# Orders of every engine written out as a table of ticks, and 16 matmuls of zeros instead of 185, in a six-layer decoder

## The chip, the cores and the metric

The kernel runs on the eight cores of one Trainium2 chip. Each core takes an eighth of the batch, 16 sequences of 64 tokens (1024 tokens of 128 features), and the cores do not speak to each other. The metric is the device time in microseconds (us) of the slowest core. TensorE is called PE here (its weight loads PEld), VectorE DVE, ScalarE ACT, GpSimd POOL, SyncE SP.

## The reference

Six layers follow each other; every one adds its result to x, and works on a layer norm of x.

```python
x = x + _L0_attn_ref(_layernorm(x), ...)              # linear attention, 16 heads of 8, rotary angles, relu
x = x + _L0_xattn_ref(_layernorm(x), ctx, ctx, ...)   # mLSTM cell, 8 heads of 16: gates, two scans, decay matrix
x = x + _L0_ffn_ref(_layernorm(x), ...)               # 8 experts, the best 2, and 2 shared ones, silu
x = x + _L1_attn_ref(_layernorm(x), ...)              # causal softmax attention, 16 heads of 8
x = x + _L1_xattn_ref(_layernorm(x), ctx, ctx, ...)   # softmax attention over the context
x = x + _L1_ffn_ref(_layernorm(x), ...)               # 20 linear experts, the best 2, gates by a small network
```

## The kernel before, in words

A core holds its x in SBUF as 8 tiles of 128 tokens. All stages go by groups of two tiles (TG = 2), so there are four groups, j = 0 to 3. The stages are `linear_attention` (la), `mlstm` (ml), `router` r0 with `silu_experts` (se), `softmax_attentions` (at, groups 0 to 3 causal, 4 to 7 over the context), and `router` r1 with `linear_experts` (le).

The order of work is the same loop on every engine: for each tick t, each stage in turn is asked what it does on this engine at t minus its start. What is due at a tick follows from rules: a stage issues group j at `EVERY * j + lag`, with a lag for each step (`NORM, PROJECT, ROPE, ... = 1, 2, 3, ...`). Every engine then runs its own instructions strictly in that order; semaphores hold an instruction until its data is there. An instruction that waits holds everything behind it on its engine.

The steps that the prediction speaks of, with lines of this kernel:

- `Idle.work` (line 62) issues matmuls of a 128x128 tile of zeros on 512 columns of bf16. They compute nothing that is used. 16 stand at the start, and others stand before waits of all stages, 185 in all.
- `mlstm`: a group is four rows (sequences). Before its rows, its gates are made: two matmuls to 8 heads x 256 tokens (565, 566), logs on ACT, six DVE operations on 8 partitions x 256 (640 to 660, with two scans), sixteen and sixteen mask products of POOL (449, 459), eight and eight of ACT (482, 502). Then each row has a matmul of scores (530), one of log decays on 40 partitions (531), a causal mask (532), an exponential of 128x256 on ACT (474), a product on DVE (607), and four small matmuls of values (546). Rows use four PSUM banks in turn, so several rows are under way at once.
- `silu_experts`: 32 units, each with two matmuls up (918), one that spreads the router's weights (941), one down (948), a silu and two DVE products (969, 975).
- `softmax_attentions`: 32 halves, each with scores on 32 rows and 64 columns of the array (1197), a maximum and a subtraction on DVE (1311, 1315), an exponential on ACT (1135), four transposes on PE (1178), a copy on ACT (1140), and values (1249). Each group also has transposes (1207, 1212), projections (1221 to 1236) and the output product (1258, 1265).
- `linear_experts`: 5 matmuls of 128x512 a tile (1413). For three of them DVE multiplies by the gates (1469), for two ACT does (1401, by 128 columns). POOL adds the five products (1436 to 1450), and DVE folds the sum and adds it to x (1484 to 1493).

```python
start[se] = start[ml] + 18
start[at] = start[se] + 34
start[r1] = start[at] + at.added(0)
start[le] = start[at] + at.ticks
```

## Time and profile before

| what | value |
|---|---|
| median of 3 runs | 327.43 us (325.15 to 328.0) |
| time of the profiled execution | 321.96 us |
| its span on the slowest core (core 4) | 319.2 us |
| spans of the eight cores | 316.1 to 319.2 us |
| DMA traffic of a core, loads and stores | 9.02 MB |

The span runs from the first to the last instruction of a core; the time of an execution also holds what lies around it, 2.8 us here. The profiled execution is 1.7% under the median of the runs. A matmul of fp32 leaves two records in the trace and one of bf16 leaves one; the counts (x8) of the trace are records, those of the order are matmuls. A program's lines are those of the kernel above; "busy" is the time in which an engine had an instruction under way, and the granted clock is the share of TensorE's full 2.4 GHz that it was given, 1.0 or 0.5 (1.2 GHz).

### The profile page before, as it was taken

How to read it: one execution, taken by the hardware profiler on the slowest of the kernel's cores; microseconds unless marked ns; L12 is line 12 of the kernel's file. 1: busy time of each engine (PE TensorE's matmuls, PEld its weight loads, DVE VectorE, ACT ScalarE, POOL GpSimd, SP SyncE). 2: the span in 40 equal slices, each digit the busy share in tenths (PEclk: the TensorE clock that was granted, in tenths of full speed). 3: DMA queues.
4: the chain of work that ended last, by engine and by line, in shares of the span. 5: the costliest groups of instructions: out<-in, count | busy, mean ns of one | idle time of the engine just before them, and what ended most of it. 6: DMA issues, size and time to landing. Idle time of an engine off the chain costs nothing.

```text
span 319.2 us, 5975 instructions; the slowest of 8 cores (316.1 to 319.2 us)
## 1 busy us (share of the span) xinstructions
PE 288.9 (90%) x2045; PEld 179.1 (56%) x2045; DVE 228.3 (72%) x644; ACT 166.0 (52%) x418; POOL 104.9 (33%) x148
## 2 busy tenths in 40 slices
PE   8697899999869899998988999999999999989691
PEld 3364445656647688774555667766756454434230
DVE  2577646794898756868779576487587359899966
ACT  3347546443276533323474675889757373638150
POOL 7444256734032000224404120222100073757460
PEclk9999999999979999999999999999998799999967
DMA  7995000000000000000000000000000000000000
GB/s 183 275 361 203 1 3 0 2 0 1 2 0 0 4 0 0 2 0 1 2 0 2 2 1 2 3 0 2 3 2 2 0 3 0 0 16 1 16 2 33
DMA packets 2290, 9.02 MB, mean 28 GB/s; under 512 B 260, under 2 KB 1284, under 8 KB 1836
## 3 DMA queue, kind: packets, MB, share of 16 engines
q1 hardware_dynamic: 1972, 7.98, 7.7%
q10 hardware_dynamic: 288, 0.66, 0.9%
q8 instruction: 16, 0.26, 0.4%
q14 instruction: 14, 0.11, 0.1%
HBM read 8.12 MB, written 0.52 MB: 27 GB/s over the span
## 4 chain that ended last, share of the span: by engine, by line
PE 56%; DVE 25%; DMA 6%; issue 6%; ACT 5%; SPq 1%; DVEq 0%; ACTq 0%
PE psum L62 8%; PE psum L918 7%; PE psum L1413 7%; DMA pack_late<-in_late 6%; PE psum L1249 4%; PE psum L1197 3%; PE psum L948 3%; PE psum L531 3%; PE psum L546 3%; PE psum L1178 2%; DVE at_nm L1311 2%; PE psum L530 2%; DVE le_prod L1469 2%; DVE r_pre L807 2%; DVE at_prob L1315 2%
## 5 line engine op out<-in xcount | busy, mean ns | idle before, releaser
L62 PE MATMUL psum<-idle_zeros 128*128 128x512 bf16 x185 | 55.8, 401 | 9.6 <-DVE se_rest L978 2.5
L1413 PE MATMUL psum<-pack_last,r_xT 128*128 128x512 f32 x80 | 42.8, 671 | 3.3 <-DVE le_prod L1469 3.0
L918 PE MATMUL psum<-r_xT,pack_late 128*128 128x256 f32 x128 | 33.3, 384 | 0.9 <-DVE se_hid L969 0.9
L62 PEld LDWEIGHTS psum<-idle_zeros 128*128 128x128 bf16 x185 | 17.2, 102 | 28.2 <-issue 7.3
L1413 PEld LDWEIGHTS psum<-pack_last,r_xT 128*128 128x128 f32 x80 | 15.6, 211 | 19.0 <-issue 13.7
L918 PEld LDWEIGHTS psum<-r_xT,pack_late 128*128 128x128 f32 x128 | 23.6, 193 | 4.2 <-DVE se_hid L969 1.3
L1135 ACT ACTIVATE at_prob<-at_prob 128x512 f32<-128x512 f32 x32 | 20.0, 626 | 8.9 <-DVE at_prob L1315 8.6
L1401 ACT ACTIVATE le_prod<-psum,r_rw 128x128 f32<-128x128 f32 x64 | 17.9, 368 | 13.0 <-DVE r_rw L799 9.5
L1436 POOL TENSOR_TENSOR le_acc<-le_prod 128x512 f32<-128x512 f32 x8 | 10.1, 1266 | 42.7 <-ACT le_prod L1401 27.1
L1140 ACT ACTIVATE at_pT<-psum 128x512 f32<-128x512 f32 x32 | 19.0, 593 | 8.8 <-PE psum L1178 8.6
L1469 DVE TENSOR_TENSOR le_prod<-psum,r_rw 128x512 f32<-128x512 f32 x24 | 16.2, 687 | 10.1 <-PE psum L1413 9.5
L1249 PEld LDWEIGHTS psum<-at_vB,at_pT 128*64 128x64 f32 x512 | 17.9, 140 | 9.8 <-issue 8.8
L1311 DVE TENSOR_REDUCE at_nm<-psum 128x8 f32<-128x512 f32 x32 | 21.7, 678 | 2.2 <-PE psum L1197 2.2
L1315 DVE TENSOR_TENSOR at_prob<-psum,at_nm 128x512 f32<-128x512 f32 x32 | 22.1, 691 | 1.1
...
L1197 PE MATMUL psum<-at_km,at_ra 32*64 32x256 f32 x256 | 21.1, 399 | 0.3 <-DVE at_prob L1315 0.3
L1249 PE MATMUL psum<-at_vB,at_pT 128*64 128x18 f32 x512 | 21.1, 216 | 0.0
L899 ACT ACTIVATE se_act_g<-psum 128x256 f32<-128x256 f32 x32 | 12.1, 381 | 16.1 <-PE psum L918 11.1
L1089 POOL TENSOR_TENSOR at_km<-at_ra,pack_late 128x256 f32<-128x256 f32 x16 | 9.7, 627 | 31.2 <-ACT at_ra L1129 30.8
L1178 PE MATMUL psum<-pack_first,at_prob 128*128 128x128 f32 x128 | 19.7, 277 | 0.0
L948 PE MATMUL psum<-se_hw,pack_late 128*128 128x256 f32 x64 | 19.1, 380 | 0.0
L975 DVE TENSOR_TENSOR se_hw<-psum,se_hid 128x256 f32<-128x256 f32 x32 | 13.5, 420 | 7.2 <-PE psum L948 6.8
(225 smaller groups left out, 588.1 us busy)
## 6 DMA issues: line engine op xcount, KB each, us to landing
pack_late<-in_late SPq DMA_DIRECT2D x1, 2924.0 KB, 20.5
...
```

The costliest lines, as they stand in the source:

```text
L62: pe.matmul(bank.ap, self.zeros[:, :], self.zeros[:, :].unsqueeze(1).to_broadcast([P, 4, P]), start=True, stop=True)
L75: act.preload_act_table_set(name)
L918: mm = pe.matmul(bank.ap[:, TOK * half:TOK * half + TOK], w1[:, half, unit, :], xT[:, TOK * k:TOK * k + TOK], start=True, stop=True)
L948: mm = pe.matmul(out_ps, w2[:, unit, :], hw[:, n % 2, :], start=(unit == 0), stop=(unit == UNITS - 1))
L1135: act.activation(p, p, ACT.Exp, scale=SCALE).then_inc(exp_done, 1)
L1178: mm = pe.transpose(pT_b.ap[:, P * c:P * c + P], prob[:, k % 2, gr, P * pr:P * pr + P], g.ident[:, :])
L1197: mm = pe.matmul(s_b[gr].ap[SEQ * i:SEQ * i + SEQ, 0:W], ra[f, u, 0, SEQ * b:SEQ * b + SEQ], km[f, u, b, :, :], start=not causal(j), stop= ...
L1249: mm = pe.matmul(o_ps[q, k % PPG, 2 * VW * n:2 * VW * n + 2 * VW], pT[:, k % 2, half, P * c + SEQ * i:P * c + SEQ * i + SEQ], vB[:, j % VB ...
L1311: dve.tensor_reduce(nm[:, k % 2, gs, :], scores(half), AX.X, ALU.max).then_inc(nm_done, 1)
L1315: dve.tensor_tensor(prob[:, k % 2, gs, :].rearrange("p g (m k) -> p g m k", m=M), scores(half), nm[:, k % 2, gs, :].unsqueeze(3).to_broadc ...
L1413: pe.matmul(bank.ap, xT[:, P * n:P * n + P], we[:, c, :], start=True, stop=True).then_inc(e_ready, 1)
L1469: dve.tensor_tensor(prod[:, n % 2, c, :].rearrange("p (e d) -> p e d", e=C), e_b(n, c).ap.rearrange("p (e d) -> p e d", e=C), rw[:, n, C * ...
```

## The change

The rules of the order are replaced by a table, `STEPS`, that gives for each stage, engine and step the tick of each group or unit; `due` looks up what is due at a tick. The stages' starts are gone, since all ticks count from the start of the program. The table's entry `zeros` says how many matmuls of zeros stand before each step: 16 at the start, and 0 everywhere else.

Besides the order, some steps are computed in another way:

- `mlstm` works by groups of four rows instead of single rows. Its gates lie on four strips of 32 partitions, one for each row, so that the logs, scans and sums run on 128x64 instead of 8x256. The masked copies of q (sixteen POOL products) are gone: the scores are sixteen matmuls of 32 rows and 64 columns on four row strips of the array. The log decay is two sums of four matmuls of 32 rows each, on four row strips. The masked copies of k move from ACT to POOL; exponential and product are one instruction each of 128x1024 a group. The four PSUM banks now belong to one group at a time. Values alternate between the two column halves of the array. Two DMAs of constants (argL, argR) are gone.
- `softmax_attentions` issues the values of both halves of a tile pair together, and the scaling of x (two 128x128 a causal group) moves from DVE to ACT.
- `linear_experts` works by groups of two tiles. DVE multiplies and adds in one instruction of 128x128 (96 of them); the products of ACT are summed on PE by a matmul with the identity (64 of them) on top of the bias in PSUM; one DVE addition a group gives x. POOL has nothing to do there.

```diff
+STEPS = {
+    "la": {
+        "pe": {
+            "project": (1, 3, 7, 15),
...
+    "zeros": {
+        "start": (16,),
+        "la_project": (0, 0, 0, 0),
...
+ZEROS = STEPS["zeros"]
+
+def due(ticks, t):
+
+    return [n for n, at in enumerate(ticks) if at == t]
+
+def last_tick(steps):
+
+    if isinstance(steps, dict):
+        return max(last_tick(v) for v in steps.values())
+    return max(steps)
...
-        for j in group(t, PROJECT):
-            if j == 1:
-                g.idle.work(pe, qkv_b[0], 6)
+        for j in due(on_pe["project"], t):
+            g.idle.work(pe, qkv_b[0], ZEROS["la_project"][j])
...
-        for r in only(t, ROWS):
-            j, u, b, bank = r // NB, r // NB % 2, r % NB, row_b[r % BANKS]
...
-            g.idle.work(pe, bank, IDLE)
-            pe.matmul(s_ps[r % BANKS], kE[:, u, b, :, :], qG[:, u, :, SEQ * b:SEQ * b + SEQ], start=True, stop=True)
-            pe.matmul(e_ps[r % BANKS], argL[:, u, b, :, :], argR[:, u, b, :, :], start=True, stop=False)
...
+        for j in due(on_pe["scores"], t):
...
+            for b in range(NB):
+                row_b[b].claim(pe)
+            for b in range(NB):
+                for hp in range(HP):
+                    f = slice(2 * HD * hp, 2 * HD * hp + 2 * HD)
+                    pe.matmul(s_ps[hp][:, SEQ * b:SEQ * b + SEQ], kE[f, u, b, :, :], qT[f, u, SEQ * b:SEQ * b + SEQ],
+                              start=True, stop=True, tile_position=(2 * HD * hp, 0), skip_group_check=True)
...
+            pe.wait_ge(argL_done, j + 1)
+            for b in range(NB):
+                r = slice(GW * b, GW * b + GW)
+                pe.matmul(e_ps[b], argL[r, u, :, :], ones_hp[r, :, :], start=False, stop=False,
+                          tile_position=(GW * b, 0), skip_group_check=True)
+            pe.wait_ge(argR_done, j + 1)
...
+                for i in range(BPT):
+                    b = BPT * k + i
+                    mm = pe.matmul(out_ps[k][SEQ * i:SEQ * i + SEQ, 2 * VW * hp:2 * VW * hp + 2 * VW], cT[:, hp, b, :],
+                                   vB[:, u, b, hp, :, :], start=True, stop=True, tile_position=(0, SEQ * i))
...
+            act.activation(dE[:, :, :, :].rearrange("p b h s -> p b (h s)"), e_all, ACT.Exp).then_inc(exps_done, 1)
...
+            dve.tensor_tensor(cT[:, :, :, :], s_all, dE[:, :, :, :].rearrange("p b h s -> p h b s"), ALU.mult).then_inc(c_done, 1)
...
-            dve.tensor_tensor_scan(cs[:, :], keep[0:NH, 0:TOK], f_min[:, :], 0.0, ALU.mult, ALU.add).then_inc(gate_step, 1)
+            dve.tensor_tensor_scan(cs[:, :], ones[:, :], f_min[:, :], 0.0, ALU.mult, ALU.add).then_inc(gate_step, 1)
...
-        for k, half in halves(t, VALUES):
+        for k in due(on_pe["values"], t):
             j = k // PPG
-            pe.wait_ge(pT_done, 2 * k + half + 1)
+            pe.wait_ge(pT_done, 2 * k + 2)
...
+                for k in range(TG):
+                    m = TG * j + k
+                    act.activation(g.x[:, m, :], g.x[:, m, :], ACT.Identity, bias=base[:, 1, k:k + 1],
+                                   scale=base[:, 0, k:k + 1]).then_inc(base_done, 1)
...
+        for n in due(on_pe["sums"], t):
+            j, i = n // NA, n % NA
+            for q in range(TG):
+                pe.wait_ge(act_prod, n * TG + q + 1)
+                for e in range(C):
+                    mm = pe.matmul(y_ps[:, q, :], g.ident[:, :], prod[:, j % 2, q, i, D * e:D * e + D],
+                                   start=False, stop=(i == NA - 1 and e == C - 1), skip_group_check=True)
...
-            pool.tensor_tensor(sum_, p[:, 0, :], p[:, 1, :], ALU.add).then_inc(acc_done, 4 if n == LAST else 1)
...
-                dve.tensor_tensor(prod[:, n % 2, c, :].rearrange("p (e d) -> p e d", e=C),
...
+            for e in range(C):
+                for q in range(TG):
+                    if e == 0:
+                        dve.wait_ge(dve_ready, n * TG + q + 1)
+                    if i or e:
+                        dve.wait_ge(acc_step, steps_before(j, i) + TG * e + q + 1 - TG)
+                    dve.scalar_tensor_tensor(out=acc[:, j % 2, q, :], in0=by_dve(j, i, q).ap[:, D * e:D * e + D],
...
-                sp.dma_start(g.argL[:, :, :, :, :], w["argL"]).then_inc(g.args_in, 16)
-                sp.dma_start(g.argR[:, :, :, :, :], w["argR"]).then_inc(g.args_in, 16)
```

The place of one row group in the mLSTM on PE, before (psum<-ml_qG,ml_kE are the scores, ml_argR the log decay, ml_causal the mask, ml_vB the values of an earlier row):

```order
L62 MATMUL psum<-idle_zeros 128x512 x2
L530 MATMUL psum<-ml_qG,ml_kE 128x256
L531 MATMUL psum<-ml_argR,ml_argL 128x256
L532 MATMUL psum<-ml_causal,ident 128x256
L546 MATMUL psum<-ml_vB,ml_cT 64x34 x4
L62 MATMUL psum<-idle_zeros 128x512 x2
L530 MATMUL psum<-ml_qG,ml_kE 128x256
L531 MATMUL psum<-ml_argR,ml_argL 128x256
L532 MATMUL psum<-ml_causal,ident 128x256
L546 MATMUL psum<-ml_vB,ml_cT 64x34 x4
L572 MATMUL psum<-pack_first,ml_q_tok 128x128 x2
```

After, at the same place (pack_mid holds ones and masks):

```order
L797 MATMUL psum<-pack_first,ctx_rows 128x64 x4
L725 MATMUL psum<-ml_qT,ml_kE 128x64 x16
L728 MATMUL psum<-ml_causal,ident 128x256 x4
L733 MATMUL psum<-pack_mid,ml_argL 128x256 x4
L738 MATMUL psum<-ml_argR,pack_mid 128x256 x4
L754 MATMUL psum<-ml_vB,ml_cT 64x34 x8
L765 MATMUL psum<-pack_first,ml_floor 64x8 x4
L789 MATMUL psum<-pack_first,ml_q_tok 128x128 x2
L797 MATMUL psum<-pack_first,ctx_rows 128x64 x4
```

A row's two zeros, three matmuls and the values of an older row have become one block a group, in which all scores, masks and decays stand before the values of two row pairs.

The contexts' attention on PE, in the middle, before (at_km the scores, at_prob the transposes, at_vB the values, at_acT the projections):

```order
L62 MATMUL psum<-idle_zeros 128x512
L1178 MATMUL psum<-pack_first,at_prob 128x128 x4
L1197 MATMUL psum<-at_km,at_ra 64x256 x4
L1249 MATMUL psum<-at_vB,at_pT 64x18 x8
L62 MATMUL psum<-idle_zeros 128x512
L1178 MATMUL psum<-pack_first,at_prob 128x128 x4
L1197 MATMUL psum<-at_km,at_ra 64x256 x4
L1221 MATMUL psum<-pack_late,at_acT 128x128 x2
L1229 MATMUL psum<-at_acT,pack_late 128x256
L1230 MATMUL psum<-at_acT,pack_late 128x256
L1249 MATMUL psum<-at_vB,at_pT 64x18 x8
```

After:

```order
L1417 MATMUL psum<-pack_late,at_acT 128x128 x2
L1393 MATMUL psum<-at_km,at_ra 64x256 x8
L1454 MATMUL psum<-pack_first,at_at 128x128 x2
L1372 MATMUL psum<-pack_first,at_prob 128x128 x4
L1445 MATMUL psum<-at_vB,at_pT 64x18 x16
L1403 MATMUL psum<-pack_first,at_an 128x128 x2
L1408 MATMUL psum<-pack_first,ctx_tokens 128x128 x2
L1372 MATMUL psum<-pack_first,at_prob 128x128 x4
L1461 MATMUL psum<-pack_late,at_atT 128x128 x2
L1393 MATMUL psum<-at_km,at_ra 64x256 x8
```

The zeros before each block of transposes are gone, the values are one block of 16 for two halves, and projections stand between other steps.

The last group of the last stage on PE, before (pack_last,r_xT are the experts' matmuls, le_rwT the bias):

```order
L1413 MATMUL psum<-pack_last,r_xT 128x512 x2
L1426 MATMUL psum<-pack_last,le_rwT 128x128
L62 MATMUL psum<-idle_zeros 128x512 x8
L1413 MATMUL psum<-pack_last,r_xT 128x512 x5
L1426 MATMUL psum<-pack_last,le_rwT 128x128
L1413 MATMUL psum<-pack_last,r_xT 128x512 x3
L1419 MATMUL psum<-pack_first,r_rw 20x128 x2
L1413 MATMUL psum<-pack_last,r_xT 128x512 x2
L1426 MATMUL psum<-pack_last,le_rwT 128x128 x3
```

After (le_prod with pack_first, the identity, are the sums of ACT's products):

```order
L1609 MATMUL psum<-pack_first,r_rw 20x128 x2
L1603 MATMUL psum<-pack_last,r_xT 128x512 x12
L1615 MATMUL psum<-pack_last,le_rwT 128x128 x2
L1621 MATMUL psum<-le_prod,pack_first 128x128 x16
L1603 MATMUL psum<-pack_last,r_xT 128x512 x2
L1609 MATMUL psum<-pack_first,r_rw 20x128 x2
L1603 MATMUL psum<-pack_last,r_xT 128x512 x2
L1615 MATMUL psum<-pack_last,le_rwT 128x128 x2
L1621 MATMUL psum<-le_prod,pack_first 128x128 x16
```

The eight zeros are gone, and 16 sums for each group stand behind the experts' matmuls, the last 16 as the last work of PE.

## Rows read from the trace of the kernel before

**Rows 1.** The page: granted TensorE clock in 40 slices of 8 us, in tenths.

```profile
PEclk9999999999979999999999999999998799999967
```

**Rows 2.** Windows by stage, core 4: window, length, busy us (instructions) of PE, PEld, DVE, ACT, POOL, clock.

```profile
0.00:42.00 42.00, 34.71 (x193) 18.80 (x193) 24.66 (x75) 20.65 (x52) 19.80 (x41) 1.00 0.62 194
42.00:84.00 42.00, 41.66 (x262) 24.58 (x261) 28.78 (x91) 18.71 (x57) 19.87 (x34) 1.00 0.01 2
84.00:94.00 10.00, 6.69 (x39) 4.50 (x39) 9.08 (x45) 5.13 (x9) 2.54 (x4) 0.83 0.00 0
94.00:151.00 57.00, 54.71 (x283) 42.15 (x282) 41.95 (x147) 23.20 (x54) 9.69 (x16) 1.00 0.00 1
151.00:243.00 92.00, 86.29 (x993) 58.21 (x994) 64.37 (x141) 63.57 (x150) 16.98 (x26) 1.00 0.01 2
243.00:319.20 76.20, 64.81 (x286) 30.89 (x285) 59.46 (x149) 34.72 (x99) 36.05 (x28) 0.89 0.02 8
```

**Rows 3.** The same windows for line 62 alone, the matmul of zeros: PE, PEld, clock.

```profile
0.00:42.00 42.00, 15.40 (x52) 5.06 (x52) 1.00 0.62 194
42.00:84.00 42.00, 9.75 (x33) 2.44 (x33) 1.00 0.01 2
...
94.00:151.00 57.00, 7.18 (x28) 2.72 (x28) 1.00 0.00 1
151.00:243.00 92.00, 13.81 (x39) 3.71 (x39) 1.00 0.01 2
243.00:319.20 76.20, 7.73 (x29) 2.80 (x29) 0.89 0.02 8
```

**Rows 4.** Groups by line and shape: busy us, mean ns of one, idle before.

```profile
L1469 DVE TENSOR_TENSOR le_prod<-psum,r_rw 128x512 f32<-128x512 f32 x24 | 16.2, 687 | 10.1 <-PE psum L1413 9.5
...
L531 PE MATMUL psum<-ml_argR,ml_argL 40*128 40x256 f32 x32 | 11.1, 428 | 0.0
...
L546 PE MATMUL psum<-ml_vB,ml_cT 128*64 128x34 f32 x128 | 10.0, 226 | 0.8 <-DVE ml_cT L607 0.5 <-DVE ml_h L599 0.3
...
L530 PE MATMUL psum<-ml_qG,ml_kE 128*128 128x256 f32 x32 | 9.5, 379 | 0.0
...
L1279 DVE SCALAR_TENSOR_TENSOR at_ra<-psum,pack_late 128x256 f32<-128x256 f32 x8 | 3.5, 480 | 7.8 <-PE psum L1230 7.8
...
L647 DVE TENSOR_TENSOR_SCAN ml_cs<-pack_mid,ml_f_min 8x256 f32<-8x256 f32 x4 | 2.7, 678 | 0.1
```

**Rows 5.** PE in order of time, end of the attention stage: start, us, line, count.

```profile
239.04 0.66 PE L1197 MATMUL psum<-at_km,at_ra 32*64 32x256 f32 x8
239.63 0.65 PE L1249 MATMUL psum<-at_vB,at_pT 128*64 128x18 f32 x16
...
245.42 1.05 PE L1249 MATMUL psum<-at_vB,at_pT 128*64 128x18 f32 x16
246.40 5.14 PE L1413 MATMUL psum<-pack_last,r_xT 128*128 128x512 f32 x6
```

**Rows 6.** Windows: two stretches of five microseconds there, core 4.

```profile
239.00:244.00 5.00, 4.25 (x62) 2.98 (x61) 2.91 (x11) 4.80 (x7) 0.00 (x0) 1.00 0.00 0
245.00:250.00 5.00, 5.00 (x24) 2.56 (x23) 4.57 (x16) 0.66 (x2) 0.00 (x0) 0.50 0.00 0
```

**Rows 7.** In order of time, last stage: start, us, engine, line, count.

```profile
287.81 2.85 PE L1413 MATMUL psum<-pack_last,r_xT 128*128 128x512 f32 x6
...
293.68 1.90 PE L62 MATMUL psum<-idle_zeros 128*128 128x512 bf16 x8
294.17 1.26 POOL L1436 TENSOR_TENSOR le_acc<-le_prod 128x512 f32<-128x512 f32 x1
294.19 1.30 DVE L806 TENSOR_TENSOR r_eq<-r_lg,r_top 128x40 f32<-128x40 f32 x1
...
300.83 0.20 DVE L806 TENSOR_TENSOR r_eq<-r_rest,r_top 128x40 f32<-128x40 f32 x1
```

**Rows 8.** The chain of waits, 270 to 276 us: start, us, piece.

```profile
272.63 0.64 PE psum L1265 x4
```

993 lines of the change are left out of this document (554 added, 439 removed).

## The prediction

> **What bounds the kernel now.** I read the windows by stage first, to see which engine fills each stage. PE is busy 83.1 of the first 94 us, 54.7 of the next 57, 86.3 of 92 in the attention and 64.8 of 76.2 in the last stage [rows 2]. No other engine comes near, except DVE in the last stage (59.5). So a change that takes work from PE can bring time in four stages. Then I read the same windows for line 62 alone: 53.9 us of that busy time, from 181 of the 185 matmuls, is multiplication by zeros [rows 3]. A window's busy time of zeros overstates them, since a lone matmul is also busy while its result drains. In a row of eight, the next work starts 1.73 us after the first, so one costs 0.216 us where work is queued behind it [rows 7]; 0.216 is the price I use wherever the zeros lie on the path, and nothing where PE would have waited anyway.
>
> Third, the clock. The page shows nines up to slice 30 with one dip, and lower digits only in slices 31, 32 and 38 to 40 [rows 1]. In the attention, 239 to 244, the clock is 1.00 with PE busy 4.25 of 5 us. Shortly behind it, 245 to 250, it is 0.50 although PE is busy all 5.00 us [rows 6]. A full queue of instructions is thus not what keeps the clock; the work just ahead of the fall was many small matmuls, transposes, 64x256 scores and 18-column values, without zeros between them. The price of the low level is in the rows too: a block of 16 records of values takes 0.65 us at 1.00 and 1.05 at 0.50, six records of experts' matmuls 2.85 and 5.14 [rows 5, 7], factors of 1.62 and 1.80. This is the question of the change: the zeros cost time, and they stand where the work is thin.
>
> **The change part by part**, in the profiled execution's time (span 319.2, and 2.8 around it).
>
> *Start to the first experts' matmuls up, now 94 us.* Of PE's 83.1 us, zeros hold 25.2 in the first two windows and about 2 in the third. The first 16 stay. Without the others some 56 us of real work are left. The new mLSTM takes more away. Scores and log decay are 9.5 + 11.1 us [rows 4], 5.2 a group. After, a group has 16 scores of 64 columns on four row strips: 32 records, at the 0.041 of the attention's values (0.65 / 16), are 1.3 [rows 5]. The log decay is two blocks of four matmuls of 32 rows and 256 columns, at L1197's 0.66 for four of that size 1.3 [rows 5]; if the strips did not run side by side, each would cost as L531's, 11.1 / 16 = 0.7, and the eight 5.6. I take the nearer row, L1197, which is also on strips: 5.2 to 2.6 a group, 10.4 in all. Values are 128 records, 10.0 us, 0.078 each; alternating between the column halves they should cost the attention's 0.041 [rows 4, 5], so 4.7 go. Of these 15 I count 10, since busy times of neighbours overlap at their ends and the gates' matmuls become more, smaller ones. So PE has 56 - 10 = 46 us of work at the full clock, some 27 of it mLSTM. DVE has 24.7 + 28.8 + 9.1 = 62.5 us. Its gates get shorter: a scan of 256 elements is 0.678 us [rows 4] and goes to 64 columns; 3.5 us a group become about 1.5, and the products gain a bit more, together -9.6, leaving 53, which can't start before the first tile has come in. At the full clock DVE, the chain of each group and the start would thus set the end, at 68 to 72 us. But mLSTM without zeros is thin work: a group's scores wait for gates, its values for an exponential and a product. I expect the low clock there. Then the 27 us of PE work cost 27 x 1.7 = 46, with la's 19 and the start's waits of 10 to 17 before them: 75 to 82; and the first group's chain of gates is no shorter. I take 82 (70 to 88), a gain of 12.
>
> *Experts of silu, 57 us.* 28 zeros at 0.216 are 6.0 us on a PE that is busy 54.7 of 57 [rows 2, 3]. The work is dense (128x256 up, spread, down), so the clock comes back soon; its start at the low clock costs 1. 52 us (50 to 55). DVE's 42 is not next: it stays under 52.
>
> *Attention, 92 us.* The 39 zeros at 0.216 are 8.4 us of a PE busy 86.3, and the scaling's move from DVE to ACT (8 times 128x128, some 0.3 each) goes from one engine with slack to another. At the full clock 84 us are left, all PE: DVE has 64 and ACT 64 of busy time [rows 2], and ACT gains a few. The order also moves projections between the halves and joins the values of two halves; a group's values then wait for two copies of ACT where they waited for one, and behind them on PE stand scores, but the transposes of the next pair go ahead of them, about 1.2 us of cover. What it costs when cover fails is one copy, about 1 us, per pair. Against the 8.4 saved stands the clock: [rows 6] shows that it falls after just this mix. If 5 to 10 of the 84 us of work run at the low level, that is +4 to +8, at 0.8 us for each. I take 91 (84 to 105), a gain of 1.
>
> *Last stage, 76.2 us.* PE: 64.8 busy of 76.2. 29 zeros go, 6.3. The clock of 0.89 here is mostly the stretch of [rows 6], whose work cost some 6 us more than at the full level; if the clock is up at its start these go too, if it is down, they stay. New are 64 sums with the identity, each 128x128 in fp32. The nearest row is L1265, also 128x128 in fp32 on the chain: four matmul records, two products of which each is two records, take 0.64 us [rows 8]. So a product costs 0.32 us, and 64 cost 20.5 (10 if the sums go at 0.16, as one record does). PE then has 64.8 - 6.3 - 6 + 20.5 = 73. DVE: 24 products of 128x512 at 0.687, 16.5, and the foldings (about 17) go; 96 multiply-adds of 128x128 come. L1279, the same operation on 256 columns, is 0.480 [rows 4]; with half the columns and the fixed part of it, 0.305 to 0.345, together 29 to 33. The slow DVE operations next to POOL's additions go: one of 128x40 took 1.30 us beside POOL and 0.20 without it [rows 7], and there is enough of this for about 9 us. So 59.5 - 34 + 33 - 9 = 50. POOL's 36 go. What was bounded by DVE, POOL and PE in turns becomes bounded by PE at 73, plus 3 at the end (last sums, one addition, the store): 76 (70 to 86), no gain. Here the new kernel gives back what removing zeros brings.
>
> Sum: 82 + 52 + 91 + 76 = 301 against 319.2; with 2.8 around it 304, 0.944 of 321.96. Against the median, 327.43, that is 309 us.
>
> **The rivals.**
>
> *The clock stays up without zeros.* The ends are then 70 + 51 + 85 + 74 = 280, with 2.8 283, by the ratio 288 us. For it speaks that PE keeps a long queue in every stage but mLSTM, and that the clock was up in slices in which few zeros stand. Against it, the fall with PE busy 4.25 of 5 us and the 0.50 with PE busy all the time [rows 6]. The Trainium skill's page "TensorE: Matmul & The Clock Gate", section "HAM oscillation — how this bites in real kernels", says that the clock falls where PE sits idle between bursts of matmuls. By that rule a kernel whose PE is busy over 90% would keep the full clock, and the time would be this rival's; the trace of [rows 6] does not agree that busyness is all. Chance 0.14.
>
> *The attention runs at 1.2 GHz, and the kernel is slower.* One mechanism: no wide matmul stands between the halves' small ones any more, the clock stays at 0.50 for most of the stage, and PE, with 84 us of work, is the bound. Each microsecond of work at the low level costs 0.6 to 0.8 us more. Without any such stretch there the sum is 294 with 84; the gain of 25 is used up when 31 of the 84 us of work run low. At 60 of 84 the stage is 132 and the span 342, with 2.8 345, by the ratio 351 us. For it: the fall just in this mix. Against it: before that fall there are 90 us at the full clock, with 39 zeros that are only 8.4 us of work, and the joined values make PE's stretches denser. Chance 0.12.
>
> *The last stage is longer.* PE's 64 sums need ACT's products, which need PE's experts; both tiles of a group share banks; if the clock is low at its start or the multiply-adds on DVE cost 0.48 like L1279, 46 instead of 33, DVE has 63 and PE 73 in turns, not beside each other. 10 us more: 314, by the ratio 319 us, and with a little more it is no change. Chance 0.14.
>
> **How the numbers follow.** The forecast has 0.60 as the likeliest: 309 us. 291 is near the first rival; 329 takes the third rival with a worse attention. What lies above is most of the second rival's, 0.1, and below 291 the first's lower part, 0.1. A measurement of this kernel tells about 1%, 3.3 us, from no change. Faster by over 1%: the forecast, the first rival and half of the third, 0.80. Within 1%: 0.08, from the third and the weak end of the second. Slower: 0.12, the second.
>
> **What would show it.** In the changed kernel: 0.5 in the clock's slices from about 35 to 75 us, and none (first rival) or most (second) between 130 and 220. The first matmul up near 82, the first scores of the attention near 134, the last near 225. The identity sums at 0.32 each and PE busy over 90% of the last stage; multiply-adds at 0.31 to 0.35; r1's 128x40 operations at 0.20 with POOL idle. The forecast is wrong in its first step if the mLSTM's part keeps 90 us or the clock is full there, in its third if the attention is over 95 or under 86, in its fourth if the sums take 0.16 or DVE, not PE, fills the stage.

## The result, and the profile after

| | before | after |
|---|---|---|
| median of the runs | 327.72 us | 273.53 us (271.87 to 275.82) |
| ratio of the runs, 95% interval | 1 | 0.839 (0.826 to 0.852) |
| spans of the eight cores | 316.1 to 319.2 us | 266.2 to 270.0 us |
| mean granted clock of the cores | 0.968 to 0.984 | 0.937 to 0.954 |

The change saves 16% where 5.6% was forecast (309 us). 273.53 lies below the range, 291 to 329. In some executions of a kernel one die, or the whole chip, shows a lower clock and takes over 1% longer: the ratios here and below are of the others alone, the medians of all. The page of the changed kernel, in 40 slices: busy tenths of PE and DVE, and the clock in tenths.

```profile
PE   8389897887999999999999999999999999999996
...
DVE  1658878785588788778878917887998878677643
...
PEclk9999998557599999999999957999999999999999
```

PE stands at 9 in nearly every slice from the eleventh on. The clock shows a hollow in slices 7 to 11, where [rows 1] had nines, and a small one in slices 24 and 25. The chain of waits, by engine and by the costliest lines:

```profile
PE 67%; ACT 12%; DVE 11%; issue 4%; DMA 3%; POOL 1%; SPq 0%; DVEq 0%; ACTq 0%; POOLq 0%
PE psum L1603 12%; PE psum L1120 9%; PE psum L1621 6%; PE psum L1372 5%; PE psum L1393 4%; PE psum L1150 4%; DMA x<-in_x 3%; PE psum L1445 3%; PE psum L725 2%; ACT L296 2%; ACT at_vB L1299 2%; PE psum L754 2%; ACT at_prob L1321 2%; PE psum L1461 1%; PE psum L963 1%
```

Two thirds of the chain are PE's. The windows by stage, of core 0, bounded by what PE issues first: the mLSTM's first scores, the first matmul up, the attention's first scores, its last values, the end (window, length, busy us and instructions of PE, PEld, DVE, ACT, POOL, granted clock; the last two columns are DMA's share and GB/s).

```profile
0.00:32.50 32.50, 25.55 (x168) 14.38 (x168) 18.91 (x60) 14.02 (x37) 17.73 (x40) 0.95 0.76 235
32.50:68.70 36.20, 29.77 (x485) 22.59 (x485) 26.78 (x105) 14.98 (x45) 11.54 (x20) 0.75 0.01 2
68.70:128.60 59.90, 58.84 (x295) 46.84 (x294) 46.01 (x182) 34.93 (x75) 10.57 (x18) 0.93 0.00 1
128.60:212.10 83.50, 80.56 (x1077) 57.15 (x1076) 69.79 (x172) 67.87 (x161) 18.09 (x28) 1.00 0.01 2
212.10:269.00 56.90, 53.93 (x252) 33.04 (x250) 37.15 (x150) 27.65 (x83) 0.00 (x0) 1.00 0.03 10
```

The mLSTM takes 36.2 us at a clock of 0.75, the experts of silu 59.9 at 0.93, the attention 83.5 and the last stage 56.9 at 1.00. PE waits 2.9 us in the attention. The attention of core 0 before, by the same marks:

```profile
152.00:261.90 109.90, 104.21 (x1145) 68.57 (x1144) 76.88 (x182) 75.82 (x183) 24.55 (x32) 1.00 0.01 2
```

PE was busy 104.2 us of it and waited 5.7. Core 5, the slowest, has the mLSTM and the attention so:

```profile
31.00:66.00 35.00, 29.39 (x482) 22.56 (x484) 26.40 (x101) 14.93 (x45) 11.47 (x20) 0.76 0.01 2
125.00:213.00 88.00, 85.05 (x1078) 60.46 (x1076) 69.69 (x172) 67.96 (x161) 18.06 (x28) 0.94 0.01 2
```

It has a low stretch in the attention as well, 10 us long, and is 4.5 us longer there than the others.

To compare the stages, I read the same four marks on all eight cores of both kernels. "Low" is the time at a granted clock of 0.5, from the same traces; a clock of 0.75 over 36.2 us is 18 us of it.

| us, all cores (us low) | before | after | gain, core 0 | forecast |
|---|---|---|---|---|
| start to the mLSTM's first scores | 41.4 to 42.5 (0) | 29.6 to 34.2 (0 to 10) | 9.5 | |
| to the first matmul up | 44.8 (0) | 34.3 to 36.2 (12 to 19) | 8.6 | 12 for both |
| to the attention's first scores | 64.5 to 65.4 (0 to 7) | 58.9 to 60.0 (7 to 9) | 5.3 | 5 |
| to its last values | 109.9, two cores 113 (0, 7) | 83.5, one core 88.0 (0, 10) | 26.4 | |
| to the end | 54.0 to 55.0 (8 to 10) | 56.9 to 58.6 (0 to 3) | -2.0 | 1 for both |

The forecast had put its marks in before at 94, 151 and 243 us of core 4. 94 is some 8 us behind the first matmul up there, and 243 some 20 us ahead of the last values, since the first experts of the last stage ran between the attention's last halves. So its stages are compared by their gains. From the attention's first scores to the end it is 164.8 us on core 0 before and 140.4 after, 24.4 of the 47.8 that this core gained.

PE at the mLSTM's beginning and in its second half, core 5:

```profile
30.91 1.12 PE L725 MATMUL psum<-ml_qT,ml_kE 32*128 32x64 f32 x32
...
37.05 0.66 PE L754 MATMUL psum<-ml_vB,ml_cT 128*64 128x34 f32 x16
...
46.41 1.99 PE L725 MATMUL psum<-ml_qT,ml_kE 32*128 32x64 f32 x32
```

The first scores come at 30.91, beside the linear attention, at the full clock: 1.12 us for 16 products. At 46.41 the same block takes 1.99, a factor of 1.78, between the 1.62 and the 1.80 of [rows 5, 7]. The attention's scores and values, and the last stage:

```profile
169.04 0.69 PE L1393 MATMUL psum<-at_km,at_ra 32*64 32x256 f32 x16
...
203.42 1.11 PE L1445 MATMUL psum<-at_vB,at_pT 128*64 128x18 f32 x32
...
205.87 1.88 PE L1603 MATMUL psum<-pack_last,r_xT 128*128 128x512 f32 x4
...
255.49 3.84 PE L1621 MATMUL psum<-le_prod,pack_first 128*128 128x128 f32 x32
...
263.55 3.84 PE L1621 MATMUL psum<-le_prod,pack_first 128*128 128x128 f32 x32
```

Where the new order puts the scores of two halves side by side, which it does five times on core 0, their 16 records take 0.69 us, where the 8 of one half alone were 0.66 [rows 5]. The values of two halves take 1.11 us as one block of 32 records, where two of 16 were 0.65 each [rows 5]. Sixteen sums with the identity (32 records) take 3.84, 0.24 each. By line and shape:

```profile
L1603 PE MATMUL psum<-pack_last,r_xT 128*128 128x512 f32 x80 | 36.4, 595 | 0.0
...
L1640 DVE SCALAR_TENSOR_TENSOR le_acc<-psum,r_rw,le_acc 128x128 f32<-128x128 f32 x88 | 24.3, 343 | 4.5 <-PE psum L1603 4.4
...
L1621 PE MATMUL psum<-le_prod,pack_first 128*128 128x128 f32 x128 | 15.5, 278 | 0.0
...
L754 PE MATMUL psum<-ml_vB,ml_cT 128*64 128x34 f32 x128 | 6.5, 259 | 1.7 <-DVE ml_cT L824 1.7
...
L725 PE MATMUL psum<-ml_qT,ml_kE 32*128 32x64 f32 x128 | 6.2, 349 | 0.0
...
L733 PE MATMUL psum<-pack_mid,ml_argL 32*128 32x256 f32 x32 | 3.9, 568 | 0.0
...
L1014 DVE TENSOR_TENSOR r_eq<-r_rest,r_top 128x40 f32<-128x40 f32 x4 | 0.8, 199 | 0.1
```

The experts' matmuls take 595 ns a record, 671 before (11 of those 80 ran at the low clock, at 1090 ns), the sums 15.5 us in all. DVE's multiply-add is 343 ns, at the top of my 0.305 to 0.345. The argL block, 3.9 us for four groups, and the scores, 6.2, were forecast at 2.6 and 5.2 at the full clock. r1's comparison takes 0.20 [rows 7].

### The profile page after: what moved, and what is told of

Its sections match the earlier page's. It is cut to its first block, busy times and chain, and to the rows that moved or that the text cites. A ratio compares the mean times of both kernels' runs of the same rounds, so it can differ in the third digit from the quotient of the medians.

```text
span 270.0 us, 6340 instructions; the slowest of 8 cores (266.2 to 270.0 us)
## 1 busy us (share of the span) xinstructions
PE 250.4 (93%) x2268; PEld 176.0 (65%) x2268; DVE 198.3 (73%) x664; ACT 159.6 (59%) x400; POOL 57.8 (21%) x106
## 4 chain that ended last, share of the span: by engine, by line
PE 67%; ACT 12%; DVE 11%; issue 4%; DMA 3%; POOL 1%; SPq 0%; DVEq 0%; ACTq 0%; POOLq 0%
PE psum L1603 12%; PE psum L1120 9%; PE psum L1621 6%; PE psum L1372 5%; PE psum L1393 4%; PE psum L1150 4%; DMA x<-in_x 3%; PE psum L1445 3%; PE psum L725 2%; ACT L296 2%; ACT at_vB L1299 2%; PE psum L754 2%; ACT at_prob L1321 2%; PE psum L1461 1%; PE psum L963 1%
## 5 line engine op out<-in xcount | busy, mean ns | idle before, releaser
L1603 PE MATMUL psum<-pack_last,r_xT 128*128 128x512 f32 x80 | 36.4, 595 | 0.0
L1120 PE MATMUL psum<-r_xT,pack_late 128*128 128x256 f32 x128 | 33.7, 402 | 0.0
L1640 DVE SCALAR_TENSOR_TENSOR le_acc<-psum,r_rw,le_acc 128x128 f32<-128x128 f32 x88 | 24.3, 343 | 4.5 <-PE psum L1603 4.4
L296 ACT ACT_TABLE_LOAD x19 | 24.4, 1283 | 2.0 <-POOL ln_eps L1773 1.6
L1582 ACT ACTIVATE le_prod<-psum,r_rw 128x128 f32<-128x128 f32 x64 | 17.3, 378 | 12.8 <-PE psum L1603 12.8
L1603 PEld LDWEIGHTS psum<-pack_last,r_xT 128*128 128x128 f32 x80 | 14.3, 189 | 14.8 <-issue 12.8
L1372 PE MATMUL psum<-pack_first,at_prob 128*128 128x128 f32 x128 | 21.0, 289 | 1.0 <-ACT at_pT L1326 0.9
L1372 PEld LDWEIGHTS psum<-pack_first,at_prob 128*128 128x128 f32 x128 | 14.6, 146 | 7.6 <-issue 6.0
L1393 PE MATMUL psum<-at_km,at_ra 32*64 32x256 f32 x256 | 19.0, 415 | 0.5 <-DVE at_prob L1511 0.2
L1445 PE MATMUL psum<-at_vB,at_pT 128*64 128x18 f32 x512 | 18.1, 216 | 0.0
L1171 DVE TENSOR_TENSOR se_hid<-psum,se_act_g 128x256 f32<-128x256 f32 x32 | 13.2, 415 | 3.7 <-ACT se_act_g L1101 3.3
L1621 PE MATMUL psum<-le_prod,pack_first 128*128 128x128 f32 x128 | 15.5, 278 | 0.0
L1621 PEld LDWEIGHTS psum<-le_prod,pack_first 128*128 128x128 f32 x128 | 14.7, 192 | 1.0 <-issue 0.5
```

Of the source, the lines that this page charges most:

```text
L296: act.preload_act_table_set(name)
L1120: mm = pe.matmul(bank.ap[:, TOK * half:TOK * half + TOK], w1[:, half, unit, :], xT[:, TOK * k:TOK * k + TOK], start=True, stop=True)
L1372: mm = pe.transpose(pT_b.ap[:, P * c:P * c + P], prob[:, k % 2, gr, P * pr:P * pr + P], g.ident[:, :])
L1393: mm = pe.matmul(s_b[gr].ap[SEQ * i:SEQ * i + SEQ, 0:W], ra[f, u, 0, SEQ * b:SEQ * b + SEQ], km[f, u, b, :, :], start=not causal(j), stop= ...
L1445: mm = pe.matmul(o_ps[q, k % PPG, 2 * VW * n:2 * VW * n + 2 * VW], pT[:, k % 2, half, P * c + SEQ * i:P * c + SEQ * i + SEQ], vB[:, j % VB ...
L1603: pe.matmul(bank.ap, xT[:, P * m:P * m + P], we[:, c, :], start=True, stop=True).then_inc(ready, 1)
```

## Experiments

Each kernel ran beside the kernel before on the same chip, and a ratio is to it. A zero is a matmul of zeros, in all of them.

**The old order without its zeros** (b_no_zeros).

```diff
-        if count:
-            bank.claim(pe)
+        if count != WARM_START:
+            return
+        bank.claim(pe)
```

> The kernel before, in its old order, with the first 16 matmuls of zeros alone (169 gone). Theory A, the zeros stood on a path that PE fills, and the clock suffers for a short stretch only: 169 x 0.216 = 36.5 us go, of which some 5 were spent in waits, and 5 to 10 come back as low clock in the mLSTM: 290 to 300 us by the profile, ratio to before 0.90 to 0.93. Theory B, the old order waits where the zeros stood and it is the new order that brings the gain: 305 to 318, ratio 0.95 to 1.0. Stage by stage, theory A wants the attention at some 86 to 88 us of its 95.

Measured: 363.8 us median of five (349.8 to 383.5) where before had 323.75. It is slower, and neither theory had that: 12% by the median, 8% in the fastest execution, which is the one that the lines below are of. The spread is part of the answer: its cores differ by 25 us. The clock of the slowest core by slices, then three cores' mLSTM (the first window of core 0, the first of core 1, that of core 3) and two cores' attention (the second windows):

```profile
PEclk9995868995569999999589755555587579998987
```

```profile
40.20:96.80 56.60, 54.79 (x251) 31.61 (x251) 32.80 (x110) 19.21 (x59) 21.06 (x37) 0.65 0.00 1
156.70:268.90 112.20, 104.16 (x1102) 68.91 (x1100) 77.03 (x181) 75.26 (x183) 24.57 (x32) 0.91 0.01 2
```

```profile
43.80:96.20 52.40, 50.07 (x251) 29.43 (x251) 33.01 (x110) 19.18 (x59) 21.01 (x37) 0.73 0.00 1
156.10:294.70 138.60, 132.75 (x1101) 87.51 (x1100) 77.27 (x182) 76.48 (x183) 24.33 (x32) 0.69 0.00 1
```

```profile
44.60:111.00 66.40, 66.40 (x251) 37.69 (x251) 32.28 (x111) 19.31 (x59) 20.96 (x37) 0.50 0.00 1
```

Before, the mLSTM took 44.8 us on every core, at 1.00. Without zeros it takes 52.4 on core 1, with the clock low for half of it, and 66.4 on core 3, wholly at 0.50 and with PE busy in all of it. The attention, 109.9 before, takes 112.2 on core 0 and 138.6 on core 1. The silu experts get 3 to 5 us shorter (60.0 to 61.5) and the last stage 0.5 to 1.5. So the zeros do cost time where work is dense, but in the mLSTM and the attention the old order needs them: they hold the clock, and without them a core is at 0.50 for 17 to 85 us of the attention.

**The same with the attention's zeros kept** (b_zeros_at): `keep` is given at the four calls of the attention and at the start.

```diff
-    def work(self, pe, bank, count):
-        if count:
+    def work(self, pe, bank, count, keep=False):
+        if count and keep:
             bank.claim(pe)
-        for _ in range(count):
+        for _ in range(count if keep else 0):
...
```

> The kernel before, in its old order, with the first 16 zeros and those of the attention alone (58 more); those of the other stages are gone. In the old order without any others, the attention (first scores to last values) had 20 to 85 us at the low clock and took 112 to 138 us. Theory A, there the zeros hold the clock in the stage in which they stand: 108 to 112 us for the attention with under 10 us low on every core, while the mLSTM keeps its 28 to 66 us low; total 325 to 340. Theory B, what the clock lacks is inherited from the stages ahead, or comes by core: the attention keeps 20 us low and more, 340 to 360.

Measured: 341.1 us (341.0 to 342.0), before 324.0. The mLSTM and the attention of core 1:

```profile
40.70:107.10 66.40, 66.40 (x251) 37.71 (x251) 32.32 (x110) 19.29 (x59) 20.99 (x37) 0.50 0.00 1
167.90:277.40 109.50, 103.80 (x1143) 68.37 (x1142) 76.92 (x182) 75.84 (x183) 24.57 (x32) 1.00 0.01 2
```

The mLSTM is at 0.50 for all of its 66.4 us, and the attention behind it at 1.00 and 109.5. On the eight cores it takes 109.5 to 114.3, with 0 to 10 us low. Theory A holds, if at the edge of its numbers (112 and 340 were its upper ends): zeros hold the clock in the stage in which they stand. The mLSTM's low clock reaches 4 to 9 us into the silu experts and isn't felt in the attention behind them.

**The new kernel with the old zeros** (a_zeros_all): the table's `zeros` has the 169 at the old steps, such as

```diff
-        "ml_scores": (0, 0, 0, 0),
+        "ml_scores": (16, 8, 8, 8),
...
-        "at_scores": (0, 0, 0, 0, 0, 0, 0, 0),
+        "at_scores": (3, 3, 3, 0, 0, 0, 0, 0),
```

> The changed kernel with 169 matmuls of zeros put back at the steps where the kernel before had them (a group's eight row zeros ahead of its scores). Theory A: PE is full, so 36.5 us come back less the low clock that they prevent (the stretch from 44 to 76 us, some 12 us): 270 + 24 = 290 to 300, ratio to before 0.90 to 0.93. Theory B, the new order leaves waits that hide them: 270 to 280, ratio 0.84 to 0.87.

Measured: 297.35 us, ratio 0.918 (0.911 to 0.925), theory A. The mLSTM, attention and last stage of core 0:

```profile
38.50:77.80 39.30, 32.86 (x522) 21.67 (x521) 24.65 (x92) 13.93 (x41) 10.26 (x18) 0.96 0.01 2
143.50:233.10 89.60, 88.40 (x1122) 62.20 (x1121) 69.39 (x170) 68.10 (x161) 18.03 (x28) 1.00 0.01 2
233.10:294.70 61.60, 58.95 (x274) 35.42 (x274) 37.10 (x149) 27.76 (x83) 0.00 (x0) 1.00 0.03 10
```

The 169 zeros cost 24 us here, 0.14 each, as some stand in waits and as they hold the clock: 3 us on core 0 in the mLSTM (3 to 9 on others, which still are 3 to 14 us low there), 6.1 in the attention, 4.7 in the last stage, the rest in the linear attention and the silu experts. This kernel has 185 zeros, as before, and takes 8% less: so much comes from order and rewriting together, which no run takes apart. In the old order taking 169 zeros away costs 8 to 12%, in the new one it brings 8.6% (0.839 against 0.918). The two parts of the change are not additive.

**Zeros in the mLSTM alone** (a_zeros_ml), 57 of them.

```diff
+        "ml_scores": (16, 8, 8, 8),
+        "ml_values": (0, 0, 0, 0, 0, 0, 0, 3),
+        "ml_floor": (6, 0, 0, 0),
+        "r0_turn": (0, 0, 4, 4),
```

> The changed kernel with the 57 matmuls of zeros of the mLSTM and of the first router's turn alone put back. They are 12.3 us at 0.216. If what they buy is the clock of the stretch from 44 to 76 us (0.5, where work costs 1.7 as much), both are about equal and the first matmul up comes at 62 to 70 us, total 266 to 276. If the low clock there costs nothing, because DVE's chain sets the pace, 278 to 283.

Measured: 283.67 us, ratio 0.876 (0.869 to 0.881). Core 2's mLSTM:

```profile
33.80:74.40 40.60, 33.73 (x515) 21.93 (x514) 24.37 (x92) 13.81 (x41) 10.26 (x18) 0.87 0.01 2
```

40.6 us at 0.87, against 34.3 to 36.2 at 0.75 without zeros. These zeros cost more than the clock they buy; part of them stand where PE would have worked, and 3 to 14 us low are left.

**Few zeros, in waits** (a_light_zeros), 23 of them where the trace of after shows PE waiting 0.4 to 1.0 us, and 8 ahead of scores.

```diff
+        "ml_scores": (0, 0, 4, 4),
+        "ml_values": (0, 0, 0, 4, 2, 0, 2, 0),
...
+        "r0_turn": (4, 3, 0, 0),
```

> The changed kernel with 23 matmuls of zeros in the mLSTM (8 ahead of values, 7 ahead of the router's turns, where PE waits 0.4 to 1.0 us, and 8 ahead of the last two groups' scores). Zeros in waits are free, those ahead of scores cost 1.7 us. The changed kernel is 12 to 19 us at the low clock in the mLSTM and 7 to 9 in the silu experts. If so few zeros hold the clock in half of this, 262 to 267 by the slowest core; if not, 270 to 274.

Measured: 272.19 us, ratio 0.839 (0.834 to 0.844), spans from 259.8 to 272.2. Core 3 ran at the full clock, and so shows the stages without the low clock, the mLSTM with the 23 zeros in it:

```profile
30.60:64.30 33.70, 28.00 (x508) 19.78 (x508) 26.71 (x104) 14.87 (x45) 11.42 (x20) 1.00 0.01 2
64.30:120.60 56.30, 54.86 (x300) 43.79 (x298) 46.14 (x183) 34.90 (x75) 10.54 (x18) 1.00 0.00 1
120.60:204.10 83.50, 80.53 (x1078) 57.17 (x1077) 69.81 (x172) 67.83 (x161) 18.07 (x28) 1.00 0.01 2
204.10:261.00 56.90, 53.87 (x250) 32.99 (x250) 37.05 (x150) 27.59 (x83) 0.00 (x0) 1.00 0.03 10
```

The mLSTM takes 33.7 us there, against 34.3 to 36.2 with 12 to 19 us low and no zeros. So the low stretch costs 1 to 3 us, and up to 1.7 more if the eight zeros ahead of scores cost their 0.216 (an estimate). PE waits 5.5 to 7.4 us there in either kernel. The silu experts take 56.3 against 58.9 to 60.0, the attention 83.5 either way. So the low clock of these two stages costs a core some 3 to 6 us, and up to 8 with those 1.7. Other cores fell in other places (0 to 14 us in the attention), and the slowest sets the time, so the median didn't move.

**More, placed where cores fell** (a_some_zeros, 41, and a_more_zeros, 47).

```diff
+        "la_project": (4, 5, 0, 0),
...
+        "at_turn": (0,) * 28 + (1, 1, 1, 1),
+        "at_scores": (0, 0, 0, 3, 0, 0, 0, 0),
...
+        "le_experts": (2, 0, 0, 0),
```

and in a_more_zeros also

```diff
-        "ml_scores": (0, 0, 4, 4),
-        "ml_values": (0, 0, 0, 4, 2, 0, 2, 0),
+        "ml_scores": (0, 4, 4, 4),
+        "ml_values": (0, 0, 2, 4, 2, 0, 2, 0),
```

> The changed kernel with 41 matmuls of zeros: the 23 of the light run and 18 more, 9 ahead of the first two projections (where PE waits 1.3 to 2.2 us), 3 ahead of the last causal group's scores, 4 ahead of the last transposes, 2 ahead of the first experts, at the places where single cores dropped to the low clock for 3 to 14 us. In the light run the undisturbed cores had spans of 260 and 261, the slowest 272. If the placed zeros hold the clock on all eight cores: spans of 260 to 264, ratio to before 0.81 to 0.82. If the low stretches just move elsewhere: the slowest at 268 to 272 again, ratio 0.83 to 0.84.

> The run with 41 zeros, and 8 more: 4 ahead of the second group's scores of the mLSTM, 4 more... 2 of them ahead of its second pair of values and 2 ahead of that group's next scores in place of none, so that the mLSTM has 29 in all. In the run with 41 the attention, the silu experts and the last stage held the full clock on all eight cores, and five cores lost 7 to 27 us to the low clock in the mLSTM (33.7 us without such a stretch, 36.5 with 7 us of it, 43.7 with 27). If the second group's zeros hold it: 34.5 to 36 us there on all cores, spans of 263 to 266, ratio 0.815 to 0.825. If the fall is set off earlier, in the end of the linear attention: 27 us low on some core again, 272 to 275 by the slowest, no better than the 41.

(The second text counts eight more; the diff has six, four and two, so 47.) Measured: 269.51 us, ratio 0.831 (0.827 to 0.835), and 269.94, ratio 0.837 (0.834 to 0.840). With 41 the attention is at the full clock on all eight cores (84.5 us). But in the execution that was profiled, of 277.23 us, two cores are 27 us low in the mLSTM and take 43.7 us there. Two of the five executions were so; in the other three no core's mean clock is under 0.981, which leaves room for 10 us low.

```profile
34.00:77.70 43.70, 39.41 (x508) 26.13 (x508) 26.92 (x104) 14.85 (x45) 11.46 (x20) 0.69 0.01 2
```

With 47 every core has 34.6 us there and none is low. The slowest and the fastest core of that run:

```profile
core 3: 268.0 us, clock 0.987
...
core 5: 262.3 us, clock 1.000
```

The spread of the cores is 5.7 us, but the time doesn't drop by more than the intervals tell: the zeros cost a little on every core (34.6 us for 33.7 in the mLSTM, 84.5 for 83.5 in the attention). The best of the study is 0.831, its interval touching those of the light run and of the changed kernel.

**The attention's order** (a_halves): the first half of each pair's values issued alone and earlier.

```diff
+    first_halves = [max(on_pe["turn"][2 * k + 1], on_pe["values"][k - 1] if k % 2 else on_pe["values"][k] - 3)
+                    for k in range(len(on_pe["values"]))]
...
-        for k in due(on_pe["values"], t):
+        for k, part in [(k, 1) for k in due(on_pe["values"], t)] + [(k, 0) for k in due(first_halves, t)]:
             j = k // PPG
-            pe.wait_ge(pT_done, 2 * k + 2)
+            pe.wait_ge(pT_done, 2 * k + part + 1)
...
```

> The changed kernel, with the first half of each pair's values issued on its own and earlier, as the kernel before did, instead of both halves in one block: the same matmuls, another order in the attention. Without zeros, the old order had 20 to 85 us at the low clock between the attention's first scores and last values, the new one 0 to 10. Theory A, the joined blocks are what holds the clock: 20 us and more low in this stretch, and it takes 92 to 115 us where the changed kernel takes 83.5. Theory B, it is the density of the whole order (PE has few waits), and the joining has no part in it: 83 to 86, total 268 to 274.

Measured: 278.3 us, ratio 0.857 (0.855 to 0.860). The attention of core 1:

```profile
127.30:215.00 87.70, 83.40 (x1078) 58.66 (x1076) 70.12 (x172) 67.49 (x161) 18.04 (x28) 1.00 0.01 2
```

87.7 us at 1.00, 4.2 more than the changed kernel, 2.8 of them busy time (16 times 0.19, the gap between 1.11 and 2 x 0.65) and the rest waits. The clock stayed up on five of the cores and was low for 3 to 10 us on three: theory A is wrong, the joined block saves 4 us by itself but isn't what holds the clock. Theory B's size was too small.

**Waits in the attention** (a_act_slow): each copy of the turned probabilities twice.

```diff
+            act.activation(pT[:, k % 2, half, :], pT_b.ap, ACT.Copy).then_inc(twice, 1)
+            act.wait_ge(twice, 2 * k + half + 1)
             act.activation(pT[:, k % 2, half, :], pT_b.ap, ACT.Copy).then_inc(pT_done, 1)
```

> The changed kernel, with ScalarE's copy of the turned probabilities done twice (32 more copies of 128x512 at 0.59 us, 19 us, and a wait between the two): no more work on PE, but more waits before its values and transposes. If waits in the attention cost only their own time, the stretch from first scores to last values goes from 83.5 to some 92 to 100, with ScalarE full. If thinner work lets the clock fall as well, it shows 20 us and more at 0.50 there, and over 100 us.

Measured: 292.84 us, ratio 0.904 (0.901 to 0.908). The attention of core 1:

```profile
124.90:226.80 101.90, 87.02 (x1077) 60.36 (x1076) 70.17 (x172) 86.09 (x192) 18.05 (x28) 0.95 0.01 2
```

PE's work and order are the same, its waits went from 2.9 to 14.9 us, and all cores have 10 to 17 us low there (101.5 to 104.6 us), where seven of eight had none; cores 4 to 7 have 10 us each. Waits bring some low clock in this mix. They don't explain the old order: without zeros core 0 waited 8.0 us in its 112.2 and core 1 only 5.9 in its 138.6, less than the 14.9 here, and they were low for 20 and 85 us. What lets the clock fall there, the smaller blocks or something else, is open.

**The mLSTM a little later** (a_ml_late).

```diff
-            "scores": (25, 34, 43, 50),
+            "scores": (30, 34, 43, 50),
...
-            "floor_turn": (27, 36, 44, 51),
+            "floor_turn": (30, 36, 44, 51),
```

> The changed kernel, with the mLSTM's first scores moved on PE behind three steps of the linear attention (its last rotated product, its last turned output) and a turn of q, where the changed kernel has them ahead: the same work, the mLSTM starts later. If the early start of the mLSTM, under the linear attention's waits, is what shortened the first stages beyond my forecast, its chain of exponential, product and values comes 2 to 4 us later and so do the first matmul up and the end: 268 to 274 by spans, 2 to 4 over the changed kernel. If PE catches up in its waits: within 1 us of it.

Measured: 284.59 us, ratio 0.881 (0.877 to 0.886), 11 us slower than the changed kernel, for two small steps of the linear attention and a turn of q that now go ahead of one group's scores. Core 1's mLSTM:

```profile
34.20:77.00 42.80, 36.48 (x473) 27.59 (x472) 23.92 (x91) 13.82 (x41) 10.27 (x18) 0.54 0.01 2
```

The first scores come 3 to 5 us later (34.2 to 37.1), as expected; but the clock is then low for 31 to 39 us, and the mLSTM takes 40.6 to 42.8 us in place of 34.3 to 36.2. Three cores also have 14 us low in the attention (89.5 us). The expectation held for the shift and missed the clock, which more than doubles the price.

**The sums on PE** (a_few_sums): 56 of the 64 left out.

```diff
-            for q in range(TG):
-                pe.wait_ge(act_prod, n * TG + q + 1)
-                for e in range(C):
-                    mm = pe.matmul(y_ps[:, q, :], g.ident[:, :], prod[:, j % 2, q, i, D * e:D * e + D],
...
+            pe.wait_ge(act_prod, n * TG + TG)
+            for q in range(TG if i == NA - 1 else 0):
+                mm = pe.matmul(y_ps[:, q, :], g.ident[:, :], prod[:, j % 2, q, i, 0:D],
...
```

> The changed kernel without 56 of the 64 sums on PE in the last stage (of each tile's ten products of ACT one 128x128 block is still added, the others are left out). They take 0.24 us each in the changed kernel's trace, 13.5 us. If PE bounds the last stage: 256 to 260. If ACT's products or DVE's multiply-adds bound it as well: 264 to 270.

Measured: 269.04 us, ratio 0.829 (0.821 to 0.836), where the changed kernel had 0.839: the intervals overlap, so the stage is what tells. The last stage of core 0:

```profile
211.90:262.20 50.30, 43.48 (x138) 21.19 (x138) 37.01 (x150) 27.58 (x83) 0.00 (x0) 0.96 0.03 11
```

50.3 to 52.5 us, for 56.9 to 58.6 with all sums. 13.5 us of PE's work are worth some 6. PE now waits 6.8 us in place of 3.0, 2.4 of it for ACT's last products ahead of the sums that are left, and 4 us are low. So PE bounds the stage, but only for some 6 us: behind it stand the waits, and the time is that of the second case of the expectation, in which ACT's products or DVE's multiply-adds bound it too.

**POOL beside the last stage** (a_pool_beside).

```diff
...
+            for n in range(N * NA):
+                pool.wait_ge(act_prod, n * TG + 1)
+                for k in range(3):
+                    pool.wait_ge(added, 3 * n + k + 1)
+                    pool.tensor_tensor(beside[:, 2, :], beside[:, 0, :], beside[:, 1, :], ALU.add).then_inc(added, 1)
```

> The changed kernel with 24 additions of 128x512 on GpSimd beside the last stage, three at each of ScalarE's products, as the kernel before had 28 instructions there (nothing of them is used). In the kernel before, a DVE operation of 128x40 took 1.30 us beside such an addition and 0.20 alone. If POOL's leaving was a part of the gain, the time from the last values to the end goes from 57 us to 63 or more. If PE alone bounds this stage and DVE has slack, it stays within 58 to 60.

Measured: 279.97 us, ratio 0.859 (0.853 to 0.865). Core 4's last stage, and its groups:

```profile
208.90:271.20 62.30, 55.86 (x250) 33.79 (x250) 45.24 (x150) 27.81 (x83) 31.82 (x25) 0.97 0.03 9
```

```profile
L1658 POOL TENSOR_TENSOR le_beside<-le_beside 128x512 f32<-128x512 f32 x24 | 30.4, 1268 | 21.6 <-ACT le_prod L1582 19.9
L1640 DVE SCALAR_TENSOR_TENSOR le_acc<-psum,r_rw,le_acc 128x128 f32<-128x128 f32 x82 | 22.5, 343 | 4.4 <-PE psum L1603 3.2 <-issue 1.1
...
L1015 DVE TENSOR_TENSOR_SCAN r_pre<-pack_last,r_eq 128x40 f32<-128x40 f32 x6 | 3.4, 566 | 0.2
```

61.5 to 63.5 us instead of 56.9. DVE's busy time grows by 8.1 us, near the 9 that I had taken off. It is not in the multiply-adds, 343 ns as before, but in the router's operations that read and write SBUF alone: the scan of r1 goes from 241 to 566 ns. Core 4 is 3.4 us low here, and the changed kernel's cores that are as low have 58.6. So POOL's leaving was worth 3 to 5 us.

**Without the first 16** (a_no_start): `"start": (0,)`.

> The changed kernel without the first 16 matmuls of zeros (3.5 us, while PE waits for the first data). If they only warm the clock for the linear attention: it starts at 0.50 there, the first scores of the mLSTM come 3 to 8 us later, total 273 to 278. If the clock would rise anyway by the time it is needed: 269 to 272.

Measured: 275.18 us, ratio 0.849 (0.843 to 0.854). The first scores come at 31.3 to 34.8 us instead of 29.6 to 34.2, so the 16 bring 1 us or 2 at most, near what can be told. The clock isn't low in the linear attention of any core, where the changed kernel had 0 to 10 us: neither case of the expectation is what happened.

## Why the prediction was wrong

*What bounds the kernel*: right. PE is busy 93% of the span after, and all that moved the time moved PE's work, waits or clock.

*The reading of [rows 5]*: the prediction has no zeros between the small matmuls ahead of the clock's fall. The lines that it leaves out hold one per half, the last right where the clock falls, with the transposes behind it at 1.06 us where four of them took 0.60:

```profile
244.11 0.53 PE L62 MATMUL psum<-idle_zeros 128*128 128x512 bf16 x1
244.43 1.06 PE L1178 MATMUL psum<-pack_first,at_prob 128*128 128x128 f32 x4
```

So this fall doesn't show what thin work without zeros does. It is also on cores 4 and 5 alone.

*Start to the first matmul up, a gain of 12*: 18 measured on core 0. (The 82 was for a mark that is 8 us behind that matmul, so 74 by the right one, and 64 to 69 were measured; the text on what would show it named the wrong mark.) The low clock came where it was expected (about 46 to 73 us on core 5), at a factor of 1.78. What failed is the step "Then the 27 us of PE work cost 27 x 1.7 = 46", of which the upper end, 82, was then taken. PE is busy 29.8 us in core 0's mLSTM, of whose 36.2 us 18 are low. The order lets the mLSTM start at 31 us beside the linear attention, and the scores of its first two groups run at the full clock; and I put nothing of the low work into waits, while 12 to 19 low us cost 1 to 3 by the light run. Even where nearly all of it is low (a_ml_late, core 1: 39 of 42.8 us) PE is busy 36.5 and not 46, so the term was too large in either case. That run also shows how near the other case was: three steps' shift, and first matmuls up at 75 to 78 us.

*Experts of silu, a gain of 5*: 5.3 measured. The low clock reached 7 to 9 us into the stage and cost 3 to 4 us, not 1 (56.3 us at the full clock in the light run), so that without it the gain would be 9; the before had lost some there as well (0 to 7 us low).

*Attention and last stage, a gain of 1 for both*: 24.4 measured on core 0, 23 on the slowest. This is the largest miss. The step that failed is "The 39 zeros at 0.216 are 8.4 us" with "At the full clock 84 us are left, all PE": it took zeros away and left the old order's other time as it was, and then set a penalty of 4 to 8 us for the clock against the rest. The clock is no part of the gain, as before and after have 1.00 on core 0 in the attention. The zeros there before:

```profile
152.00:261.90 109.90, 15.56 (x44) 4.19 (x44) 1.00 0.01 2
```

Of the 26.4 us between 109.9 and 83.5, 44 zeros at 0.216 are 9.5 (an estimate; put back into the new order, where some of them lie in waits, they cost 6.1). Early experts' matmuls, 9.5 us before and 3.8 after, are 5.7. PE's waits are 2.8 (5.7 and 2.9), the values in joined blocks 3.4 (20.7 us busy and 17.3; a_halves gives 4 with the waits), and the scores, of which five pairs of halves stand side by side, 3.0 (21.1 and 18.1). The 2 that are left are in part eight records of projections that now come ahead of the stage. These shares are read from busy times of the two kernels; of them only the zeros and the joined values were tried by themselves. So beside the zeros the order and the joined blocks make some 11 us, which I had priced at nothing. The penalty of 4 to 8 us for the clock was 0 on seven cores and 4.5 on the slowest.

*Last stage*: the sums were mis-sized, 20.5 us for 15.5 (0.24 each, not 0.32; the 0.64 of [rows 8] is for two products alone, with what follows the last one, and the sums come 16 in a row), and worth only about half of their length when taken away (a_few_sums). PE is busy 54 us there and not 73: I had let the zeros go at 6.3 from a busy time in which they took 7.7, and kept work of the attention and of the router in the window that the new order does earlier. The multiply-add (0.343) and POOL's part (8 us of DVE, worth 3 to 5 of the stage) were right. The stretch of [rows 6] was not "mostly" the 0.89 of this window: it is 7 of its 17 low us on core 4, and stands in the attention by the marks here. The other 8 to 10, on all cores, are behind 299 us, and of these 0 to 3 are left after. That PE becomes the bound was right. By the marks here the stage takes 2 us longer, but with the 5.7 us of experts' matmuls that stood ahead of it before, so it gave some 4 us where no gain was forecast.

*The rivals*: the first (the clock stays up, 288 us) gave the nearest time for a wrong reason: the clock fell, and the time was below it still. The page that it cites, "TensorE: Matmul & The Clock Gate" of the Trainium skill, section "HAM oscillation — how this bites in real kernels", says that the clock falls where PE is idle between bursts. a_act_slow agrees (14.9 us of waits, 10 to 17 us low). In the old order without zeros the fall itself may be such a case, since it comes in the linear attention, where PE waits 12 to 14 us; but then there are 66.4 us at 0.50 with PE busy in all of them. On those three cores being busy with small work did not bring the full clock back. The second rival (the attention at 1.2 GHz, slower than before) is what the old order does without its zeros, 85 us low on the worst core of an execution of 349.8 us; I had the mechanism and gave it to the wrong order. The third (the last stage 10 us longer) didn't come. So the sign of removing the zeros depends on the order, or on the rewriting that came with it. What both bring without the zeros, of which I had counted a part in the mLSTM and nothing in the attention, is half of the result: 8% with all zeros in. A kernel with the old computation in the new order was not run, so the two aren't told apart.
